# Sums over d on four row tiles in one phase, outer products in two PSUM banks, and a new order of head, early steps and middle operands

**Profiler page.** How to read it: one execution, slowest core, us unless ns; L and a number is a source line. 1 busy time by engine, 2 the same in 40 slices (tenths; PEclk the granted TensorE clock), 3 DMA queues, 4 the chain that set the end, 5 groups by cost and what they waited for, 6 DMA issues and landing times.

```text
span 238.8 us, 4085 instructions
## 1 busy us (share of the span) xinstructions
PE 201.5 (84%) x1446; PEld 152.8 (64%) x1462; DVE 173.7 (73%) x250; ACT 155.7 (65%) x327; POOL 136.2 (57%) x132
## 2 busy tenths in 40 slices
PE   0474874959595959999899999999998999999996
PEld 0142442536454648878687778787877787878994
DVE  4588967698988875898898778989877789741000
ACT  2604737585857765787889677978787878736103
POOL 3777777777878777777777777777770000000000
PEclk9995996799979997999999999999999999999999
DMA  5661593100000101010101010000000000000000
GB/s 177 194 179 12 143 393 99 18 8 10 6 8 6 13 6 13 6 13 8 11 4 13 6 11 8 9 8 8 8 6 1 3 0 3 1 0 3 0 0 0
DMA packets 10839, 8.44 MB, mean 35 GB/s; under 512 B 6403, under 2 KB 9859, under 8 KB 10692
## 3 DMA queue, kind: packets, MB, share of 16 engines
q1 hardware_dynamic: 5864, 5.66, 7.5%
q0 software_dynamic: 4096, 1.06, 5.1%
q10 hardware_dynamic: 860, 1.48, 1.9%
HBM read 7.85 MB, written 0.01 MB: 33 GB/s over the span
## 4 chain that ended last, share of the span: by engine, by line
PE 61%; ACT 5%; DVE 5%; issue 4%; ACTq 0%; DVEq 0%
PE top_ps L904 11%; PE sums_ps L879 8%; PE h_ps L847 8%; PE h_ps L848 7%; PE h_ps L854 7%; PE h_ps L1034 4%; PE outer_ps L831 3%; PE top_ps L930 2%; PE turn_ps L870 2%; PE h_ps L842 2%; PE top_ps L917 1%; PE top_ps L922 1%; PE turn_ps L809 1%; ACT products_hi L550 1%; ACT diag L626 1%
## 5 line engine op out<-in xcount | busy, mean ns | idle before, releaser
L323 POOL DMA_INDIRECT emb<-table,rows_sb x128 | 136.0, 1063 | 42.3 <-issue 38.4
L455 DVE TENSOR_TENSOR products_lo<-products,products_hi 128x1024 fp32r<-128x1024 f32 (+1 forms) x54 | 53.2, 1007 | 22.1 <-ACT products_hi L550 19.4
L550 ACT ACTIVATE products_hi<-products 128x1024 fp32r<-128x1024 f32 (+1 forms) x54 | 46.4, 880 | 12.4 <-issue 7.6
L443 DVE TENSOR_TENSOR products<-outer_ps,kept 128x1024 f32<-128x1024 f32 x32 | 38.8, 1213 | 5.4 <-ACT kept L550 4.6
L847 PE MATMUL h_ps<-products_hi,w_hi 128*128 128x512 f32 x86 | 42.5, 494 | 0.0
L550 ACT ACTIVATE sums<-sums_ps 128x320 f32<-128x320 f32 x61 | 26.7, 437 | 15.8 <-PE sums_ps L879 14.7
L904 PE MATMUL top_ps<-sums,w_sb 128*128 128x128 f32 x234 | 32.8, 287 | 4.3 <-ACT hot_sb L550 2.7
L848 PE MATMUL h_ps<-products_hi,w_lo 128*128 128x512 f32 x86 | 34.8, 405 | 0.0
L904 PEld LDWEIGHTS top_ps<-sums,w_sb 128*128 128x128 f32 x234 | 30.6, 199 | 4.9 <-issue 4.0
L854 PE MATMUL h_ps<-products_lo,w_hi 128*128 128x512 f32 x86 | 25.9, 403 | 0.8 <-DVE products_lo L455 0.8
L879 PE MATMUL sums_ps<-diag,h1t 64*128 64x160 f32 x248 | 25.2, 322 | 0.0
(11 more groups left out here) (107 smaller groups left out, 283.4 us busy)
## 6 DMA issues: line engine op xcount, KB each, us to landing
w_sb<-w SPq DMA_DIRECT2D x1, 2496.0 KB, 10.5
emb<-table,rows_sb POOLq DMA_INDIRECT x128
wtop_sb<-wtop SPq DMA_DIRECT2D x2, 512.0 KB
parts<-hot_sb SPq DMA_DIRECT2D x45, 7.0 KB
hot_all<-rows_dram SPq DMA_DIRECT2D x1, 672.0 KB
sums<-hot_table ACTq DMA_DIRECT2D x1, 464.0 KB, 3.6
sums<-w_ab ACTq DMA_DIRECT2D x1, 448.0 KB, 4.3
sums<-w_ba ACTq DMA_DIRECT2D x1, 448.0 KB, 5.2
```

Of the source, the lines that this page charges most:

```text
L323: nc.gpsimd.indirect_dma_start(emb[k][:, j, :], None, table, bass.IndirectOffsetOnAxis(ap=rows_sb[:, n, j:j + 1], axis=0),).then_inc(gathe ...
L443: nc.vector.tensor_tensor(products[h][:, PIECES[0], :], second.broadcast_to([P, 2, COLS]), others[:, 0:2, :], ALU.mult).then_inc(product_r ...
L455: nc.vector.tensor_tensor(products_lo[h][:, tiles, :], products[h][:, tiles, :], products_hi[h][:, tiles, :].bitcast(F32), ALU.subtract).t ...
L550: return nc.scalar.activation(out_, in_, ACT.Copy)
```

**Starting point.**

| what | value |
|---|---|
| median of 3 runs | 242.69 us (241.8 to 243.41) |
| the profiled execution | 241.25 us, its span 238.8 us |
| PE busy | 201.5 us (84%) |
| PEld busy | 152.8 us (64%) |
| VectorE (DVE) busy | 173.7 us (73%) |
| ScalarE (ACT) busy | 155.7 us (65%) |
| GpSimd (POOL) busy | 136.2 us (57%) |

**Reference program.**

```python
e = stack([tbl_f[ids[:, f]] for f in range(39)], axis=1)      # 512 x 39 x 16
x0 = h = e
for W in (W0, W1):                                            # 128 outputs each
    Wr = W[:, :, 0].reshape(128, 39, Hk)
    h = einsum('bfd,bqd,hfq->bhd', x0, h, Wr)                 # layer 1: 39 x 39 pairs, layer 2: 39 x 128
    outs.append(h)
z = sum(concatenate(outs, axis=1), axis=2)                    # sum over d
h = maximum(concatenate([z, dense_ctx], axis=1) @ W_top1 + b_top1, 0)
h = maximum(h @ W_top2 + b_top2, 0)
y = h @ W_top3
```

**Patch.**

- The sums over d of a block are made in one phase on four row tiles of 32 partitions: 16 calls of 80 columns instead of 8 of 160. Each row tile has a bank of its own, one of them turn_ps. The copies of ScalarE stay four a block.
- The outer products have two banks instead of three; the third outer operand takes the bank of the first, once ScalarE has copied that.
- The middle operand of the next block is placed and kept after the sums of the block before have left turn_ps; ScalarE keeps it behind the four copies of sums.
- The outer operands of the next block are placed after the first half of the layer instead of ahead of it.
- From block 5 on, the split into parts and the stack of the block after next come earlier on VectorE and ScalarE.
- In the head, the DMAs of w0_ab, w0_ba and ident go from ScalarE's queue to SyncE's, behind the hot rows of the first chunk, the splits of w0 come later, and the first block's rows are split sooner.
- In the early steps, lookups, masked copies and one-hots change their order, and six warm-up matmuls come into step 1.

The functions of VectorE move ahead of the head unchanged, except `multiply`; the diff leaves that move out.

```diff
--- before.py
+++ after.py
@@ -44,9 +44,9 @@
 TILES = 2 * PER_HALF
 
 GROUPS = 4
-ROW_TILES = 2
+ROW_TILES = 4
 PER_TILE = P // ROW_TILES // D
-SUMS = 4
+SUMS = ROW_TILES
 PER_SUM = BLOCK // SUMS
 SUM_COLS = PER_SUM * SLOTS
 CHUNK_BLOCKS = 4
...
@@ -67,6 +67,8 @@
 
 MADE = {0: [(1, 4), (1, 5), (1, 6)], 1: [(2, 0), (2, 1), (2, 2), (2, 3), (2, 4)],
         2: [(2, 5), (2, 6), (3, 0), (3, 1), (3, 2)], 3: [(3, 3), (3, 4), (3, 5), (3, 6)]}
+
+PARTS_FIRST = CHUNK_BLOCKS + 1
 
 DENSE_STEP = CHUNK_BLOCKS + 2
 LOOKED_UP = {0: MADE[0], 2: MADE[1], 3: MADE[2][:2], 4: MADE[2][2:] + MADE[3]}
...
@@ -162,10 +164,10 @@
         top2_sb = sb("top2_sb", [P, M2, CHUNK], F32)
 
 
-        outer_ps = psum("outer_ps", [P, OPERANDS - 1, COLS], F32)
+        outer_ps = psum("outer_ps", [P, OPERANDS - 2, COLS], F32)
         h1_ps = psum("h1_ps", [P, COLS], F32)
         turn_ps = psum("turn_ps", [P, COLS], F32)
-        sums_ps = psum("sums_ps", [P, 2, 512], F32)
+        sums_ps = psum("sums_ps", [P, ROW_TILES - 1, 512], F32)
         top_ps = psum("top_ps", [P, 512], F32)
         emb_rows_ps = turn_ps[:, 0:GROUPS * SLOTS]
 
...
@@ -242,27 +244,29 @@
         def group(t, g):
             return t[:].rearrange("p b d -> p (b d)")[:, g * P:(g + 1) * P]
 
-        def last_sums(i):
-
-            return (sums_ps[:, 0], sums_ps[:, 1], h1_ps, turn_ps)[i][:, 0:SUM_COLS]
+
+        def sums_bank(r):
+            return (turn_ps, sums_ps[:, 0], sums_ps[:, 1], sums_ps[:, 2])[r][:, 0:SUM_COLS]
+
+        def last_sums(r):
+            return (h1_ps, sums_ps[:, 0], sums_ps[:, 1], sums_ps[:, 2])[r][:, 0:SUM_COLS]
 
         def last_top1(m):
-
-            return (outer_ps[:, 0], outer_ps[:, 1], outer_ps[:, 2], sums_ps[:, 0])[m][:, 0:CHUNK]
+            return (outer_ps[:, 0], outer_ps[:, 1], turn_ps, sums_ps[:, 0])[m][:, 0:CHUNK]
 
         def last_top2(m):
-            return (turn_ps, top_ps)[m][:, 0:CHUNK]
+            return (sums_ps[:, 1], top_ps)[m][:, 0:CHUNK]
...
+        last_y = sums_ps[0:1, 2, 0:CHUNK]
+
+        def copy_sums_args(k, c, r, ps):
+
+            to = sums[:, c % 2].rearrange("p f (s g r j) -> p f s g r j", g=GROUPS, r=ROW_TILES, j=PER_TILE)
+            return (to[:, :, k % CHUNK_BLOCKS, :, r, :],
+                    ps.rearrange("p (g j f) -> p f g j", g=GROUPS, j=PER_TILE))
 
         block = ctx.enter_context(nc.Block())
 
...
@@ -275,14 +279,17 @@
                 .then_inc(rows_saved, DMAS_IN)
             sp.dma_start(place_sb[:], place).then_inc(select_loaded, DMAS_IN)
             sp.dma_start(masks_sb[:], masks).then_inc(select_loaded, DMAS_IN)
-            sp.dma_start(id_rest_sb[:], id_rest).then_inc(rest_ids_loaded, DMAS_IN)
             sp.wait_ge(rows_saved, DMAS_IN)
             rows_on_all = rows_dram.rearrange("u b -> (u b)")[None, :].broadcast_to([P, HOT * BATCH]) \
                 .rearrange("p (u b) -> p u b", u=HOT)
             sp.dma_start(hot_all[:, :, 0:CHUNK], rows_on_all[:, :, 0:CHUNK]) \
                 .then_inc(first_rows_spread, DMAS_IN)
+            sp.dma_start(w0_ab_sb[:], w0_ab).then_inc(w0_loaded, DMAS_IN)
+            sp.dma_start(w0_ba_sb[:], w0_ba).then_inc(w0_loaded, DMAS_IN)
             sp.dma_start(hot_all[:, :, CHUNK:], rows_on_all[:, :, CHUNK:]) \
                 .then_inc(rest_rows_spread, DMAS_IN)
+            sp.dma_start(id_rest_sb[:], id_rest).then_inc(rest_ids_loaded, DMAS_IN)
+            sp.dma_start(ident_sb[:], ident).then_inc(ident_loaded, DMAS_IN)
             sp.dma_start(wtop1_dense_sb[:], wtop1_dense).then_inc(dense_loaded, DMAS_IN)
             sp.dma_start(dense_sb[:], dense).then_inc(dense_loaded, DMAS_IN)
 
...
             def multiply(n, k, h, first):
...
-                second = outer_ps[:, 1 + h:2 + h, :]
+                second = outer_ps[:, 1 - h:2 - h, :]
...
@@ -390,6 +479,10 @@
             dve.wait_ge(hot_rows_of_tile_ready, 1)
             for u in range(HOT):
                 one_hot_columns(0, u)
+            dve.wait_ge(w0_loaded, 2 * DMAS_IN)
+            nc.vector.tensor_tensor(w0_ab_sb[:], w0_ab_sb[:], w0_ba_sb[:], ALU.add) \
+                .then_inc(w0_step, 1)
+            split(0, 0, True)
             dve.wait_ge(w0_step, 2)
             nc.vector.tensor_tensor(w0_lo[:], w0_ab_sb[:], w0_hi[:].bitcast(F32), ALU.subtract) \
                 .then_inc(w0_step, 1)
...
@@ -508,23 +516,32 @@
                     take_third(n + 1, k + 1)
                     stack_parts(n + 1, k + 1, False)
                 take_lo(n, 1, False)
+                parts_first = more > 1 and n >= PARTS_FIRST
+                if parts_first:
+                    take_rest(n + 2, k + 2, False)
+                    take_third(n + 2, k + 2)
+                    split_squares(n)
+                    stack_parts(n + 2, k + 2, False)
                 if more:
                     multiply(n + 1, k + 1, 0, False)
-                split_squares(n)
+                if not parts_first:
+                    split_squares(n)
                 if more:
                     take_lo(n + 1, 0, False)
-                if more > 1:
+                if more > 1 and not parts_first:
                     take_rest(n + 2, k + 2, False)
+                made = MADE.get(n, ())
+                for c, u in made[:1]:
+                    one_hot_columns(c, u)
                 if more and n + 1 >= SPREAD_BY_ACT:
                     spread_rows(n + 1, k + 1)
-                if more > 1:
+                if more > 1 and not parts_first:
                     take_third(n + 2, k + 2)
                     stack_parts(n + 2, k + 2, False)
-                for c, u in MADE.get(n, ()):
+                for c, u in made[1:]:
                     one_hot_columns(c, u)
 
 
-            split(0, 0, True)
             dve.wait_ge(rest_ids_loaded, DMAS_IN)
             number_rows(id_rest_sb, rows_sb[:, CHUNK_BLOCKS:BLOCKS], 4)
             dve.wait_ge(rest_rows_spread, DMAS_IN)
...
@@ -683,35 +700,44 @@
                 if first:
                     take_second(n + 1, k + 1)
                 take_hi(n, 1, False)
+                parts_first = more > 1 and n >= PARTS_FIRST
+                if parts_first:
+                    take_first(n + 2, k + 2, use, False)
                 if mlp:
                     keep_top1(c, 0)
                 if more:
                     keep_outer(n + 1, k + 1, 0, False)
+                keep_sums(n - 1, k - 1, sums_c, [0])
+                if parts_first:
+                    take_second(n + 2, k + 2)
+                keep_sums(n - 1, k - 1, sums_c, [1])
+                square_hi(n, k, False)
+                keep_sums(n - 1, k - 1, sums_c, [2, 3])
+                if more:
                     keep_middle(n + 1, k + 1, False)
-                keep_sums(n - 1, k - 1, sums_c, [0])
-                square_hi(n, k, False)
-                keep_sums(n - 1, k - 1, sums_c, [1])
                 if mlp:
                     keep_top1(c, 1)
                 if more:
                     take_hi(n + 1, 0, False, [0])
-                keep_sums(n - 1, k - 1, sums_c, [2])
+                early = n + 1 < SPREAD_BY_ACT
+                if early:
+                    spread_rows(n + 1, k + 1)
+                if n in TAKEN_OUT:
+                    keep_hot(TAKEN_OUT[n])
                 if more:
                     take_hi(n + 1, 0, False, [1])
-                if more > 1:
+                if more > 1 and not parts_first:
                     take_first(n + 2, k + 2, use, False)
                 if mlp:
                     keep_top2(c)
                 if c is not None and k % CHUNK_BLOCKS == 3:
                     keep_z2(c)
-                keep_sums(n - 1, k - 1, sums_c, [3])
-                if more > 1:
+                if early:
+                    keep_h1(n, False)
+                if more > 1 and not parts_first:
                     take_second(n + 2, k + 2)
-                if more and n + 1 < SPREAD_BY_ACT:
-                    spread_rows(n + 1, k + 1)
-                keep_h1(n, False)
-                if n in TAKEN_OUT:
-                    keep_hot(TAKEN_OUT[n])
+                if not early:
+                    keep_h1(n, False)
                 if mlp:
                     keep_y(c)
 
...
@@ -724,9 +750,6 @@
             act.dma_start(hot_bounds_sb[:], hot_bounds).then_inc(hot_ids_loaded, DMAS_IN)
             act.dma_start(hot_iota_sb[:], hot_iota).then_inc(hot_table_loaded, DMAS_IN)
             act.dma_start(hot_table_sb[:], hot_table).then_inc(hot_table_loaded, DMAS_IN)
-            act.dma_start(w0_ab_sb[:], w0_ab).then_inc(w0_loaded, DMAS_IN)
-            act.dma_start(w0_ba_sb[:], w0_ba).then_inc(w0_loaded, DMAS_IN)
-            act.dma_start(ident_sb[:], ident).then_inc(ident_loaded, DMAS_IN)
             act.wait_ge(zeroed, 1)
             copy(warm[:], zero_sb[0:1, :]).then_inc(top_free, 1)
             act.wait_ge(hot_table_loaded, 2 * DMAS_IN)
@@ -735,8 +758,6 @@
                 .then_inc(hot_rows_of_tile_ready, 1)
```

(152 more changed lines are left out.)

7 lines of the change are left out of this document (1 added, 6 removed).

**Forecast.** TensorE was taken to bound the kernel from about 100 us on. Sums and return -11.7 us, stall +7, head and early steps -0.5 made about -5 us: 237.5 us, range 230 to 246.

**Effect.** The changed kernel takes 253.98 us (median of 4, 252.81 to 256.26) against 242.25 us before (4 runs): ratio 1.05, 95% interval 1.039 to 1.061. It is slower by about 12 us. The profiled execution of the changed kernel took 256.26 us, the longest of its four, with a span of 254.4 us, so differences between the two traces (15.6 us of span) are somewhat larger than that of the medians.

A forecast was written before the change was run, and what follows sets the result against it.

The forecast's parts named there:

- The saving on the sums: Sums on TensorE: four row tiles side by side take 0.9 instead of 1.48 us; with one return, 0.78 us a block, 11.7 us.
- The saved return: TensorE, sums back to layer: one of two returns, which cost 0.43 instead of 0.23 us, falls away in each block.
- The danger named: Sums on TensorE: weight loads pass one after the other, 32 issues take 1.6 us, nothing is saved, and the time is 247 us.
- the price of the late middle operand: TensorE before the rows: ScalarE keeps the operand behind 2.9 us of work, TensorE has about 2.5; 0.5 us stall in 14 blocks, 7 us.
- The early steps: Head and early steps, where TensorE idles: about 2 us of idle time given back, of which six warm-up matmuls take 1.5 us.
- The claim that TensorE bounds the steady blocks: From about 100 us on: TensorE bounds the kernel, as the chain of waits is an unbroken row of its matmuls.

**Why the prediction was wrong.**

The forecast was a gain of 5 us, to 237.5 us, and the kernel became 12 us slower, at 253.98 us.

In this part a step is the work on one block, and its turn is the transposes with which TensorE begins it; turn 4 is that of the first block of the second chunk. The loss was 9 us between turns 0 and 4 (61.6 instead of 52.7 us) and 6 us between turns 4 and 15 (130.5 instead of 124.2 us) in the traces, whose difference is larger than that of the medians.

**The main cause.** The fourth bank of the sums is turn_ps, the bank in which the middle operand of the next block is placed. With the sums there, the operand can be placed only after them and the first of their copies, and it is kept after all four copies and a square. VectorE's products of the next block need it. VectorE in a steady step, first of the changed kernel, then of the kernel before:

```profile
165.52 1.83 DVE L423 TENSOR_TENSOR products_lo<-products,products_hi 128x1024 fp32r<-128x1024 f32 x2 [0.66 <-ACT products_hi L567]
...
170.33 1.18 DVE L411 TENSOR_TENSOR products<-outer_ps,kept 128x1024 f32<-128x1024 f32 x1
```

```profile
152.54 1.83 DVE L455 TENSOR_TENSOR products_lo<-products,products_hi 128x1024 fp32r<-128x1024 f32 x2 [0.53 <-ACT products_hi L550]
154.28 1.22 DVE L443 TENSOR_TENSOR products<-outer_ps,kept 128x1024 f32<-128x1024 f32 x1
```

In the changed kernel the products start 3.0 us behind the end of the low part before them (167.35 to 170.33 us), in the kernel before at once. Two things end there at nearly the same time: ScalarE has kept the operand at 170.2 us, and VectorE is through with the parts, the squares and the stack, which the change put ahead of the products, at 170.4. Without these VectorE stood idle for 2.2 us until the operand was kept, so the operand alone is enough for the delay. Behind the products come the high part, the low part and the masked rows, and TensorE's turn needs the masked rows; so the delay comes back to TensorE in each block. Two runs show it. With the middle operand placed and kept ahead of the sums (which meant leaving out one row tile's sums, a quarter of their issues) and the parts put back behind the products, the kernel took 238.65 us, with the sums still in one phase and the same two outer banks; turns 0 to 4 took 55.3 us and turns 4 to 15 119.9 us. With the parts put back but the operand left late it took 259.58 us. The steady step fell from 11.7 to 10.4 us only when both were undone: with the operand early but the parts still ahead of the products it was 11.9 us, with the parts put back and the operand late 12.1 us. The missing sums themselves save next to nothing, as three row tiles took 1.05 us a block and four 1.07.

**The saving on the sums: right in kind, almost twice too large.** The prediction had four row tiles side by side, 32 issues in 0.9 us instead of 1.48, and one of two slow returns to the layer saved, together 0.78 us a block. The trace shows 1.07 us from the first issue to the next matmul of the layer, against twice 0.75 before: 0.4 us a block. The saved return was a misreading. Only the first phase was followed by the layer, and its first matmul took 0.33 us to the next start; the one behind the single phase takes 0.34 us, so that return is still there. The second phase was followed by the placing of the rows, four issues in 0.11 us before and 0.12 us after, so there was nothing to save. The 0.4 us does show once the operand is early and the parts are put back: 10.4 us a step instead of the 10.8 of the kernel before. The danger named, that weight loads pass one after the other whatever the row tile, did not come true; rounds of four take 0.11 us.

**The step that failed: the price of the late middle operand.** The prediction saw the four copies and the square ahead of it, but priced them as TensorE's own wait for the rows, 0.5 us in 14 blocks, 7 us. TensorE's idle time (in brackets) in a steady step of the changed kernel, ahead of the rows' placement and ahead of the turn:

```profile
170.25 0.27 PE L841 MATMUL turn_ps<-place_sb,stack 128*128 128x40 bf16 x4 [0.21 <-ACT kept L567]
...
175.01 0.63 PE L896 MATMUL turn_ps<-ident_sb,h_sb 128*128 128x128 f32 x4 [1.04 <-DVE diag L441]
```

The wait that was priced is 0.2 us. What was left out is the second reader: the same operand starts VectorE's products, and VectorE had little slack: from 100 to 200 us it was busy for 84.4 us before. After, it was busy for 79.7 us in the same stretch, and waited more. The loop through VectorE costs 1.0 us more in a steady step, ahead of the turn and not at the rows. Both together are about 1.3 us instead of 0.5; less the 0.4 us saved on the sums, which the prediction had booked as a gain, that is the step's growth from 10.8 to 11.7 us.

**The early steps: the sign was wrong.** The prediction gave them 2 us of gain less 1.5 us for the warm-up matmuls. They lost about 9 us between turn 0 and turn 4. The outer operands have two banks instead of three, so those of the next block wait for the products of the second half. VectorE took these only after its one-hots (2.6 us of them from 70.4 us on, where TensorE idled 3.14 us), and in TensorE's order the sums and the middle operand stood behind. With the one-hots moved behind those products 7 of the 9 us came back (54.8 us instead of 61.6, 52.7 before), and the kernel took 248.75 us. With the middle operand early instead, as much came back (55.1 us), and it took 247.53 us. Two outer banks in the kernel before, without the rest, took 242.14 us, no more than without them, and 54.4 us between turns 0 and 4. The granted clock was lower too: 0.82 of full speed from 40 to 100 us instead of 0.90. Behind the idle 3.14 us it was 0.52 from 75 to 82 us, the lower of its two levels (1.2 GHz) for nearly all of that stretch, and issues of the layer started 0.43 us apart instead of 0.23.

**The new place of the parts.** The prediction did not price it. To take the parts, the squares and the stack ahead of the products is worth 5 to 6 us as long as the middle operand is late (253.98 against 259.58 us) and costs 9 us once it is early (247.53 against 238.65 us).

**The claim that TensorE bounds the steady blocks** was true of the kernel before and misled: VectorE was 84% busy too, and its waits for the high part in a step of 10.8 us were 1.2 us (0.53 and 0.66 us). With the masked rows taken in the wait for the high part instead of behind the low part, one edit that leaves all else late, the changed kernel took 250.52 us, and most of its steady steps 10.5 to 10.9 us. Turns 4 to 15 took 125.4 us, against 124.2 in the kernel before. So most of the steady loss needs both, the late operand and the masked rows behind the low part.

Not settled is how the early loss divides between the waits named and the lower clock, nor what the moved DMAs and the six warm-up matmuls are worth; turn 0 was 0.7 us later in the changed kernel's trace, and between 0.4 us earlier and 1.0 us later in those of its variants, so no gain in the head is seen.

**What to carry to other kernels.**

When a stage is given one more PSUM bank, the price is paid by whoever had that bank: list every reader of what is placed in it, and follow each one to the next thing that TensorE waits for, instead of pricing only the wait of the engine whose work is reordered. An unbroken row of matmuls in the chain does not mean slack elsewhere: before a producer is put behind other work, compare its delay with the idle time that its consumer has in one period (here 3.0 us of delay against 1.2 us of waits in a step). A filler that helps while an operand is late can hurt once the operand is early, so the two are to be tried together.

The Trainium skill, TensorEngine Tiling (Array Packing), section Gotcha 1: PSUM Pressure, says that row tiling raises the pressure on PSUM because different row tiles write to different banks. This case agrees in so far as the fourth row tile took a bank from the middle operand, and the kernel became 12 us slower; no run here shows what row tiles sharing a bank would do.

**What the runs showed of the hardware.**

An issue of the sums with 160 columns took 0.74 / 4 = 0.19 us on each of two row tiles of 64 partitions, one with 80 columns 0.11 us on each of four row tiles of 32. So halving the columns saved 0.08 us of 0.19, and by that about 0.03 us of an issue do not go with the columns (an estimate from these two numbers, as the partitions of a row tile were halved as well). Three row tiles took as long as four: 24 issues 1.05 us, 32 issues 1.07 us.

The first full-height matmul behind the sums took 0.33 us to the start of the next one in the kernel before and 0.34 us in the changed kernel, where the next ones took 0.23 us; so each return cost 0.1 us, whether from two row tiles or from four. The Trainium skill, TensorEngine Tiling (Array Packing), section Key Properties, says that a change of tiling mode drains TensorE. The trace is in line with that.
